# The input-offset term of an attention output: its row sums taken from VectorE to TensorE

**Profiler page.** The page is one execution under the profiler, slowest core; times in us unless marked ns, Lnnn a source line. Parts: engine busy times, 40 slices in busy tenths (PEclk is TensorE's granted clock), DMA queues, the critical chain, the costliest instruction groups (busy, mean ns, idle before and its releaser), DMA issues.

```text
span 693.3 us, 14087 instructions
## 1 busy us (share of the span) xinstructions
PE 649.3 (94%) x4456; PEld 590.2 (85%) x4456; DVE 466.1 (67%) x1291; ACT 400.1 (58%) x934; POOL 370.6 (53%) x331
## 2 busy tenths in 40 slices
PE   8897999999999999999999999999999999889895
PEld 6686988899888988898989888998889887779895
DVE  5874365667666667575766576667667567998986
ACT  4882247564656565746574566447664758545552
POOL 6882176555843675185726473548354914441564
PEclk9996799999999999999999999999999999999998
DMA  7307013610360035213331334114510482000001
GB/s 238 106 1 180 3 45 78 160 55 1 96 156 35 18 91 124 50 38 91 85 74 53 76 77 97 53 38 83 129 53 0 107 236 74 9 1 1 1 17 46
DMA packets 23551, 49.85 MB, mean 72 GB/s; under 512 B 3168, under 2 KB 16352, under 8 KB 21600
## 3 DMA queue, kind: packets, MB, share of 16 engines
q1 hardware_dynamic: 22144, 47.82, 27.0%
q10 hardware_dynamic: 1376, 1.64, 0.7%
HBM read 16.94 MB, written 1.05 MB: 26 GB/s over the span
## 4 chain that ended last, share of the span: by engine, by line
PE 63%; ACT 12%; DVE 12%; issue 7%; POOL 3%; DMA 1%; ACTq 1%; DVEq 0%; POOLq 0%; SPq 0%
PE J L839 11%; PE J L841 10%; PE J L840 10%; PE J L872 5%; ACT Pb L1156 4%; DVE PTl L1297 3%; PE SC L859 3%; PE SC L861 3%; PE SC L862 3%; PE SC L860 3%; ACT kvraw L1251 3%; PE SC L863 3%; POOL rstd L710 3%; PE SC L1052 2%; PE SC L1053 2%
## 5 line engine op out<-in xcount | busy, mean ns | idle before, releaser
L1297 DVE TENSOR_TENSOR PTl<-J,PTh 128x512 fp32r<-128x512 f32 (+1 forms) x192 | 102.9, 554 | 73.3 <-ACT PTh L1139 73.2
L1156 ACT ACTIVATE Pb<-SC,nm 128x128 f32<-128x128 f32 (+7 forms) x128 | 94.7, 740 | 33.6 <-DVE nm L1366 32.8
L1366 DVE CUSTOM_DVE_ANT_0 SC<-SC,mask 128x128 f32<-128x128 f32 (+7 forms) x128 | 97.3, 760 | 19.0 <-PE SC L863 18.1
L872 PE MATMUL J<-ident,Pb 128*128 128x128 f32 x576 | 87.5, 279 | 14.2 <-ACT Pb L1156 13.6
L1139 ACT ACTIVATE PTh<-J 128x512 fp32r<-128x512 f32 (+1 forms) x192 | 88.2, 491 | 9.2 <-PE J L872 8.4
L839 PE MATMUL J<-PTh,Vh 128*128 128x256 f32 x320 | 88.2, 275 | 4.9 <-DVE PTl L1297 4.9
L840 PE MATMUL J<-PTl,Vh 128*128 128x256 f32 x320 | 89.5, 280 | 0.0
L841 PE MATMUL J<-PTh,Vl 128*128 128x256 f32 x320 | 89.4, 279 | 0.0
L872 PEld LDWEIGHTS J<-ident,Pb 128*128 128x128 f32 x576 | 63.6, 141 | 23.6 <-ACT Pb L1156 17.2
L1139 ACT ACTIVATE ATh<-J 128x256 fp32r<-128x256 f32 x64 | 24.5, 383 | 96.4 <-PE J L841 95.6
L859 PE MATMUL SC<-KNh,QNh 128*128 128x128 f32 (+2 forms) x192 | 70.0, 365 | 0.1
(11 more groups left out here) (305 smaller groups left out, 1889.6 us busy)
## 6 DMA issues: line engine op xcount, KB each, us to landing
KK<-RK SPq DMA_DIRECT2D x30, 512.0 KB, 6.3
QS<-RQh SPq DMA_DIRECT2D x15, 256.0 KB, 6.9
QS<-RQl SPq DMA_DIRECT2D x15, 256.0 KB, 5.8
KX<-KX SPq DMA_DIRECT2D x14, 256.0 KB, 2.4
QX<-QX SPq DMA_DIRECT2D x14, 256.0 KB, 2.4
r_kv<-in_W_ckv SPq DMA_DIRECT2D x7, 384.0 KB, 3.4
r_o<-in_W_o SPq DMA_DIRECT2D x18, 128.0 KB, 2.1
r_qn<-in_W_qT SPq DMA_DIRECT2D x16, 128.0 KB, 2.1
```

The source lines that it names most:

```text
L872: last = pe.transpose(o[:, tile(j - 4 * c)], Pb[i % 2][:, tile(j)], ident[:, :])
L1156: act.activation(Pb[i % 2][:, w], SC[i % 2][:, s], ACT.Exp, bias=nm[:, i % 2:i % 2 + 1], scale=-1.0, accum_out=sm[:, b, i:i + 1]).then_inc ...
L1297: dve.tensor_tensor(o, i, h.bitcast(F32), ALU.subtract).then_inc(done[kind], 1)
L1366: dve.tensor_tensor_reduce(out=SC[i % 2][:, s], in0=SC[i % 2][:, s], in1=mask[:, 128 * (7 - i):S], scale=-SCALE, scalar=HIGH, op0=ALU.add, ...
```

**Starting point.**

| what | value |
|---|---|
| median of three runs | 693.34 us (692.65 to 695.12) |
| time of the profiled execution | 695.12 us, span in the trace 693.3 us |
| mean granted TensorE clock | 0.98 |
| TensorE busy, matmuls | 649.3 us (94%), 4456 matmuls |
| VectorE busy | 466.1 us (67%) |
| ScalarE busy | 400.1 us (58%) |
| GpSimd busy | 370.6 us (53%) |
| window 300 to 380 us (inner heads) | TensorE 77.64 of 80.00 us, VectorE 51.91, ScalarE 47.58, GpSimd 46.55 |
| window 540 to 620 us (last pair) | TensorE 71.63 of 80.00 us, VectorE 61.96 |

**Reference program.**

```python
# x: 1024 x 256, NH = 16, IH = 8, VD = 128
...
io = sparse_out.mean(axis=2)[:, :, None, :VD]          # one vector per index head
io = jnp.broadcast_to(io, (B, IH, S, VD))              # the same for every token
io = jnp.repeat(io, NH // IH, axis=1)                  # two heads share one
attn = attn + io
out = attn.transpose(0, 2, 1, 3).reshape(B, S, NH * VD) @ W_o
...
x = layernorm(x + out)
```

**Change tried.** The sum over heads is now done on TensorE. In each head a step `rw` multiplies a weight tile made of the column `iocol` broadcast to 128 columns with `Woh` and `Wol`, as three matmuls of 256 columns into a bank J, and VectorE adds that bank to `row`. The closing matmul with ones (`rwt`) is gone. The `skip` that stood beside each `rw` is gone: `rw` takes its bank. The io columns are split into a high and a low part once. `Woh` and `Wol` are now also made for the two heads that are loaded again, and GpSimd may overwrite them only when the matmuls of `rw` have read them. Some steps stand elsewhere in the slots of the odd heads (`qp` 1, `kt` 1, `io`, `rw`), and the exponential of the last tile of these heads stands one step earlier.

```diff
@@ -121,7 +121,8 @@
 
 
         ioT = sb("ioT", [128, IH])
-        iocol = sb("iocol", [128, 1])
+        ioThl = sb("ioThl", [128, IH, 2], F32R)
+        iocol = sb("iocol", [128, 2], F32R)
         row = sb("row", [128, D])
 
         r_kv = sb("r_kv", [128, K, 2 * HD])
...
@@ -280,16 +281,18 @@
         exp_done = sem("exp_done")
         rs_ready = sem("rs_ready")
         tp_ready, pt_lo = ready["tc"], done["tc"]
-        io_ready, rw_done = sem("io_ready"), sem("rw_done")
+        io_hi, io_ready = sem("io_hi"), sem("io_ready")
         row_added = sem("row_added")
         side_dve = sem("side_dve")
         side_exp = sem("side_exp")
 
 
         PER = {"xs": 4, "qc": T, "qm": 4, "kv": 4, "kpe": 2, "qp": 2, "qps": 2, "kt": 2, "ab": 1, "qn": 2,
-               "vs": 1, "pv": 4, "wo": 4, "side": 13, "tc": NCH, "wb": 1, "rwt": 1, "wtot": 3, "ht": 2}
+               "vs": 1, "pv": 4, "wo": 4, "side": 13, "tc": NCH, "wb": 1, "rw": 1, "wtot": 3, "ht": 2}
 
         def count(kind, unit, c):
+            if kind == "rw":
+                return unit - 1
             return PER[kind] * unit + c + 1
...
@@ -298,7 +301,7 @@
         PAIR_KINDS = ("io", "kv", "kpe", "qp", "kvn", "kvn2", "ropek", "ropeq", "wkv", "wqp")
 
         def unit(kind, off, p):
-            if kind in ("wtot", "ht", "rwt"):
+            if kind in ("wtot", "ht"):
                 return off
             return p + off if kind in PAIR_KINDS else 2 * p + off
...
@@ -368,7 +371,6 @@
                 add(7, True, ("ug", 0, 0), ("ug", 0, 1), ("ln1n", 0, 1))
 
             add(0, tail, *t(m, 7), ("wo", m, 2))
-            add(1, b == 1 and more and not first, ("qp", 1, 1))
             add(1, tail, ("pv", m, 3))
             add(1, True, *t(h, 0))
             if b == 0:
...
@@ -380,7 +382,7 @@
                 add(3, more, ("kpe", 1, 0))
                 add(3, True, ("pv", h, 0), *t(h, 2), ("ab", n, 0))
                 add(4, more, ("kpe", 1, 1), ("ropek", 1, 0))
-                add(4, True, *t(h, 3), ("wo", h, 0), ("rw", n, 0), ("skip", 0, 0))
+                add(4, True, *t(h, 3), ("wo", h, 0), ("rw", n, 0))
                 add(4, last, ("io0", 0, 0))
                 add(4, True, ("qn", n, 0))
                 add(4, more, ("wosp", h + 2, 0), ("wqn", h + 2, 0), ("wqp", 1, 0))
...
@@ -394,13 +396,12 @@
                 add(7, True, ("pv", h, 2), *t(h, 6))
             else:
                 add(0, last, ("rw", 3, 0))
-                add(1, last, ("rwt", 0, 0))
                 add(0, first, ("side", 0, 10))
                 add(1, first, ("side", 0, 11))
                 add(2, first, ("side", 0, 12))
                 add(0, more and not first, ("qp", 1, 0))
                 add(0, more, ("kvn", 1, 0))
-                add(1, more and not first, ("ropeq", 1, 0))
+                add(1, more and not first, ("qp", 1, 1), ("ropeq", 1, 0))
                 add(1, more and not first, ("kvn2", 1, 0))
                 add(1, more, ("stk", n, 0))
                 add(2, True, *t(h, 1), ("wo", m, 3))
...
@@ -408,19 +409,19 @@
                 add(2, more and not first, ("kvn2", 1, 1))
                 add(3, more and not first, ("kt", n, 0))
                 add(3, True, ("pv", h, 0), *t(h, 2))
+                add(3, more and not first, ("kt", n, 1))
                 add(3, first, ("ab", n, 0), ("kvn2", 1, 0))
                 add(4, True, *t(h, 3), ("wo", h, 0))
-                add(4, more and not first, ("kt", n, 1), ("ab", n, 0))
+                add(4, more and not first, ("ab", n, 0))
                 add(4, first, ("kvn2", 1, 1), ("kt", n, 0))
                 add(5, True, ("pv", h, 1), *t(h, 4))
                 add(5, first, ("kt", n, 1))
                 add(5, more, ("qn", n, 0), ("vs", n, 0), ("stq", n, 0))
                 add(4, first, ("io", 1, 0))
                 add(6, more, ("qn", n, 1))
-                add(4, more and not first, ("io", 1, 0))
+                add(6, more and not first, ("io", 1, 0))
                 add(6, True, *t(h, 5), ("wo", h, 1))
-                add(5, more, ("rw", n, 0))
-                add(6, more, ("skip", 0, 0))
+                add(6, more, ("rw", n, 0))
                 add(7, more, ("wosp", h + 2, 0), ("wqn", h + 2, 0))
                 add(7, True, ("pv", h, 2), *t(h, 6))
             if last:
...
@@ -428,7 +429,7 @@
                 if b == 1:
                     late_steps()
 
-            exp_at = [[2, 2, 2, 2, 2, 2, 2, 2], [2, 2, 2, 2, 2, 2, 2, 3 if more else 2]]
+            exp_at = [[2, 2, 2, 2, 2, 2, 2, 2], [2, 2, 2, 2, 2, 2, 2, 2]]
             s = []
             for i in range(T):
                 e = min(exp_at[b][i], len(slots[i]))
...
@@ -568,8 +569,7 @@
                     rows = W_qT[bass.ds(u * NOPE, NOPE), :]
                     sp.dma_start(r_qn[:, :, :].rearrange("p r n -> p (r n)"), rows).then_inc(ld_qn, 16)
                 if kind == "wosp":
-                    wait(sp, wo_split, min(u, NH) if isinstance(u, int) else u)
-                    wait(sp, rw_done, u - 2)
+                    wait(sp, wo_split, u)
                     head = u % NH if isinstance(u, int) else u
                     sp.dma_start(r_o[:, :], W_o[bass.ds(head * NOPE, NOPE), :]).then_inc(ld_o, 16)
...
@@ -730,8 +730,9 @@
                     if kind == "wqn" and not (isinstance(u, int) and u == 0):
                         split(ld_qn, 16 * u + 16, r_qn[:, :, :], Wqnh[:, :, :], Wqnl[:, :, :], wqn_hi, wqn_ready,
                               ready["ab"], u, u)
-                    if kind == "wosp" and not (isinstance(u, int) and u in (0, NH, NH + 1)):
-                        split(ld_o, 16 * u + 16, r_o[:, :], Woh[:, :], Wol[:, :], wo_hi, wo_split, ready["ab"], u, u)
+                    if kind == "wosp" and not (isinstance(u, int) and u == 0):
+                        hold(gp, ready["ab"], min(u, NH) if isinstance(u, int) else u)
+                        split(ld_o, 16 * u + 16, r_o[:, :], Woh[:, :], Wol[:, :], wo_hi, wo_split, ready["rw"], u - 2, u)
                     if kind == "vs":
                         b = off % 2
                         hold(gp, kvn_done, 4 * (p + off // 2) + 2 * b + 2)
...
@@ -1005,9 +1006,10 @@
                 if kind == "wb":
                     pe.wait_ge(ld_w0, LD_W0)
                     last = mm(o[:, 0:1], lhsT=r_wv, rhs=kvb[:, :], start=True, stop=True)
-                if kind == "rwt":
-                    pe.wait_ge(rw_done, NH)
-                    last = mm(o[:, 0:D], lhsT=onesf[:, :], rhs=row[:, :], start=True, stop=True)
+                if kind == "rw":
+                    pe.wait_ge(io_ready, p + off // 2)
+                    pe.wait_ge(wo_split, u + 1)
+                    last = three(o[:, 0:D], iocol[:, 0:1].to_broadcast([128, 128]), iocol[:, 1:2].to_broadcast([128, 128]), Woh[:, :], Wol[:, :], True, True)
                 if kind == "wtot":
                     pe.wait_ge(abs_done, 2 * c + 2)
                     last = mm(o[:, 0:2], lhsT=onesf[:, :], rhs=asum[:, 2 * c:2 * c + 2], start=True, stop=True)
...
@@ -1157,7 +1159,7 @@
                                        scale=-1.0, accum_out=sm[:, b, i:i + 1]).then_inc(exp_done, 1)
                     if kind == "qmb" and c == 3:
                         kind, o = "qm", J[bank_of[("qm", 0, c)]]
-                    if kind in ready and not (kind in ("side", "wb", "wtot", "wo", "rwt", "h2", "qc") or
+                    if kind in ready and not (kind in ("side", "wb", "wtot", "wo", "rw", "h2", "qc") or
                                               kind in ("qp", "qps") and isinstance(u, int) and u == 0):
                         act.wait_ge(ready[kind], count(kind, u, c))
                     if kind == "tc":
...
@@ -1528,21 +1530,20 @@
                     if kind == "io":
                         if isinstance(u, int) and u == 1:
                             dve.wait_ge(done["side"], 13)
-                        dve.tensor_copy(iocol[:, :], ioT[:, bass.ds(u, 1)]).then_inc(io_ready, 1)
+                            dve.tensor_copy(ioThl[:, :, 0], ioT[:, :]).then_inc(io_hi, 1)
+                            dve.wait_ge(io_hi, 1)
+                            dve.tensor_tensor(ioThl[:, :, 1], ioT[:, :], ioThl[:, :, 0].bitcast(F32), ALU.subtract).then_inc(io_hi, 1)
+                            dve.wait_ge(io_hi, 2)
+                        pair = ioThl[:, bass.ds(u, 1), :].rearrange("p a n -> p (a n)")
+                        dve.tensor_copy(iocol[:, :], pair.bitcast(F32)).then_inc(io_ready, 1)
                     if kind == "io0":
-                        dve.wait_ge(rw_done, NH - 2)
-                        dve.tensor_copy(iocol[:, :], ioT[:, 0:1]).then_inc(io_ready, 1)
+                        dve.wait_ge(ready["rw"], NH - 2)
+                        dve.tensor_copy(iocol[:, :], ioThl[:, 0, :].bitcast(F32)).then_inc(io_ready, 1)
                     if kind == "rw":
-                        dve.wait_ge(io_ready, p + off // 2)
-                        dve.wait_ge(ld_o, 16 * u + 16)
```

(14 more changed lines are left out.)

**Outcome.** Change in run time: +0.94%.

The changed kernel takes 699.89 us (median of nine runs, 697.52 to 703.88) against 692.65 us for the kernel before in its own nine runs (691.23 to 695.93). The ratio of the two sets of runs is 1.0094, 95% interval 1.0064 to 1.0125: about 6.5 us slower, while the two medians lie 7.2 us apart. That is inside the forecast range of 691.5 to 702.0 us and on the forecast side.

The account below looks back on a forecast made before the run. TensorE was taken to bound the kernel: 693.3 us plus 6.4 for new matmuls, minus 0.4 for the removed closing pair, 1.5 hidden in waits and 0.5 from moved steps, gives 697.3 us, range 691.5 to 702.0.

Parts of the forecast that it names:

- TensorE bounds the inner heads: From 170 to 560 us TensorE was said to wait only 12.3 of 390 us, about 3%, the rest being closely spaced matmuls.
- priced at 0.40 us a product: TensorE time for 48 added matmuls, three in each of 16 heads: 16 x 0.40 = 6.4 us added.
- some of the new matmuls fill waits for the exponential: New matmuls just ahead of an exponential wait were to hide a fifth to a third of the added time, 1.5 us.
- The moved steps were given 0.5 us of gain: Moved steps of the odd heads could win or lose part of the same waits; 0.5 us of gain was taken.
- VectorE's time does not set the end: On VectorE a 477 ns operation becomes an addition of about the same size; no gain, with some 52 of 80 us busy.
- two more weight splits on GpSimd fit into the last pair: Two added weight splits in the last pair of heads should fit GpSimd's idle time; no time was added for them.
- slow side: Case in which TensorE waits some 0.3 us more a head, giving 702 us.
- the additional bank to be emptied makes TensorE wait: One of two slow-case reasons, beside the moved exponential: some 0.3 us more TensorE wait a head, giving 702 us.
- The strongest way to the faster side: New places of kt, qp and the last exponential close say 9 of 12.3 us of waits with the new matmuls: 690 us.

**Why the prediction was right in direction and range, and wrong in its terms.**

The kernel became slower, 699.89 us against 692.65 us (ratio 1.0094), where 697.3 us was forecast with 691.5 to 702.0 as the range. The largest part of the net loss is a step that the forecast gave no cost: the one-time split of the io columns on VectorE in the first pair of heads. It takes 2.04 us at a place where the kernel before has one copy of 0.14 us, ahead of the row maximum and of the eviction that frees TensorE's next bank. TensorE waits 2.58 us instead of 0.61, then runs at a lower granted clock until about 121 us (down to 0.50), and the stretch from the `ab` product made during head 1 to that made during head 2 grows from 34.40 to 38.06 us, 0.4 us of it for the one new product there. With this step two slots earlier and everything else as changed, the stretch took 34.45 us and the kernel 693.85 us, a ratio of 1.0018 to the kernel before (0.9996 to 1.0039). With the split alone added to the kernel before, the stretch took 37.78 us and TensorE waited 2.62 us. That kernel's median was 1.0% over the kernel before, but its trace shows only the 3.4 us of the stretch.

Point by point:

- That TensorE bounds the inner heads was right: in the kernel before it waits for about 2.2 us in a pair of heads of 72.6 us.
- The new matmuls were priced at 0.40 us a product from a product of the same form, 6.4 us in all. With the new matmuls but the moved steps put back, a pair took 73.72 us instead of 72.60: the added work cost 1.12 us a pair, 0.56 a product, so the price was too low. The broadcast weights cost nothing extra (277 ns a matmul).
- That some of the new matmuls fill waits for the exponential, 1.5 us in all, was wrong. With the moved steps put back, the waits in a pair are the same with and without the new matmuls, 1.8 and 0.4 us.
- The moved steps were given 0.5 us of gain. They are worth 0.92 us a pair with the new matmuls (73.72 to 72.80 us), 4.5 us from the `ab` product made during head 2 to that made during head 13 (412.13 to 407.62 us): mis-sized by a factor of nine. By these two terms a pair of the changed kernel is only 0.20 us longer than before. Two of the four moves and the earlier exponential, without the new matmuls, made the kernel 0.4% faster (689.45 us).
- "VectorE's time does not set the end", since it is busy for 52 of 80 us, is the step that failed. It was read from an average over inner heads and for the 16 repeated additions, which did become shorter (415 instead of 477 ns). The one-time split on the same engine got no term at all. It runs once, in a head where the next matmul was already waiting for VectorE.
- That two more weight splits on GpSimd fit into the last pair was right as far as the time shows: the stretch behind the product made during head 13 grew by only 0.20 us (143.58 to 143.78), with new products in it and the closing matmuls gone.

So the forecast sum came near by errors that cancelled. Without the split it added 4.0 us. In the traces everything but the stretch with the split adds 1.6 us, since the matmuls cost more than priced but the moves gave back far more than 0.5 us, and the stretch with the split adds 3.66 us. That the number came close is luck.

Of the slow side, "the additional bank to be emptied makes TensorE wait" was the wrong reason: the new products wait for their bank 1.6 us in all, in six places, while all waits of TensorE from 170 to 560 us fell from 12.3 to 7.8 us. The strongest way to the faster side, new places that close 9 us of the waits, was real in part, 4.5 us, and paid for the matmuls only. The medians lie 2 us further apart than the aligned traces account for (5.3 us). The changed kernel's longer executions (699.89 us and more) had a mean granted clock of 0.970 to 0.981, its shorter ones 0.983 to 0.986, and the median is the shortest of the longer ones, while the kernel before's median is a shorter one; that this makes the 2 us is likely and not shown.

**What to carry to other kernels.**

A small operation that runs once can cost more than a loop's added work: here 3.4 us, against a net 1.6 us for nearly all of the 48 new matmuls and the moves that came with them. Look at what stands directly behind it on its engine and at who waits for that, not at the engine's busy share. Put one-time set-up work where its own engine sits idle, and the engine that it was seen to wait for (here GpSimd) as well; here that was the move of one step, which shortened its stretch by 3.6 us and the median by 6.0 us. When a change also moves steps, measure the moves and the new work apart: here the new work alone cost 1.12 us a pair and with the moves 0.20 us, and the moves were worth 4.5 us over 11 heads with the new work and 2.2 us without it (there with one move, of `io`, left out). And when executions of one kernel fall into groups, compare traces from a common instruction on, and like with like.

**What the runs showed of the hardware that was not expected.**

VectorE casts of 8 and 2 numbers per partition took 0.89 and 0.98 us at one place and 0.16 and 0.17 us at another. In the slow cases they end together with a GpSimd instruction: the first ends at 114.50 us and GpSimd's at 114.48 (112.11 + 2.37); the second at 115.72 and 115.71 (114.67 + 1.04). In the fast case GpSimd was idle: it ended its work at 105.01 us and started again at 110.76. The same holds for a later copy of `iocol` in the changed kernel; its VectorE line, and GpSimd's, which ends at 197.81 us:

```profile
197.16 0.66 DVE L1538 CAST iocol<-ioThl 128x2 fp32r x1
```

```profile
195.43 2.38 POOL L743 TENSOR_TENSOR Vl<-kvraw,Vh 128x1024 fp32r<-128x1024 f32 x1
```

The cast ends at 197.82 us. Together the two casts took 1.54 us longer than in the fast case, out of 2.04 us for the split. The Trainium skill, page "SBUF — State Buffer", section "Who interferes with whom", says that VectorE shares a pair of ports with GpSimd, that copies and casts can take it, and that whoever comes second is blocked until the other's instruction ends. The trace agrees with that, to 0.02 us in three places, and even for two numbers per partition. By that rule the 1.54 us were spent waiting for GpSimd. No run kept the split at its place with GpSimd idle, so what the split would cost there by its other 0.5 us is not shown. The kernel before has a copy of one number per partition at 116.58 us, while GpSimd was at work (an instruction from 116.30 to 118.66 us), which took 0.14 us and did not wait.

The granted clock fell from 1.00 to 0.50 (2.4 to 1.2 GHz) after waits of 2.57, 2.58 and 2.62 us of TensorE in three kernels, and did not fall after the waits of 0.55 and 0.61 us at the same place. Matmuls of 512 columns then started 0.43 us apart instead of 0.23. With the split alone added, a wait that had grown by 2.01 us cost the stretch 3.38 us; in the changed kernel, where it grew by 1.97 us, the stretch lost 3.66 us, the new product included.
